# Attention block kernel: the second unit's Q and K row moves go from SyncE's DMA queue, whole, to GpSimd's, in two sets of head positions

## What was changed

Unit 1's twelve moves leave SyncE's queue. GpSimd issues them instead, as 24 moves of 64 KB: head positions 0 and 2 (g = 0) of Q as soon as Q is written, those of K as soon as K is written, and then positions 1 and 3 (g = 1) of Q and of K. Each kind and set has a semaphore of its own. TensorE waits for set 0 ahead of the max matmuls of position 0 (slot 0) and for set 1 ahead of those of position 1 (slot 3). ScalarE's writes of unit 2's QE and KE still wait for both sets of their kind. The thresholds of the old semaphores of unit 1's tile fall by one unit. The rest of the kernel is as it was.

```diff
--- before.py
+++ after.py
@@ -325,6 +325,7 @@
         s_ones = sem("s_ones")
         s_first = {kind: [[sem(f"s_first_{kind}{g}{h}") for h in range(2)] for g in range(len(FIRST_HEADS))]
                    for kind in "qk"}
+        s_second = {kind: [sem(f"s_second_{kind}{g}") for g in range(2)] for kind in "qk"}
         s_e, s_d1, s_sc = sem("s_e"), sem("s_d1"), sem("s_sc")
         s_whi, s_wlo = sem("s_whi"), sem("s_wlo")
         s_st, s_ag, s_eps, s_rstd, s_xh = (sem(n) for n in ("s_st", "s_ag", "s_eps", "s_rstd", "s_xh"))
@@ -401,6 +402,9 @@
                 if 4 * b + o == 0:
                     if j in (0, 1, 2) and s == 0:
                         wait_first_rows(pe, j)
+                elif 4 * b + o == 1:
+                    if k in (0, 3):
+                        wait_second_rows(pe, j)
                 elif k == 0:
                     wait_rows(pe, b, o)
                 wait_emptied(pe, ring_before[entry])
@@ -597,6 +601,9 @@
                 if 4 * b + o == 1:
                     for g in range(len(FIRST_HEADS)):
                         wait_first_rows(act, g, kind)
+                elif 4 * b + o == 2:
+                    for g in range(2):
+                        wait_second_rows(act, g, kind)
                 else:
                     wait_rows(act, b, o - 1, kind)
             nc.scalar.activation(E[:, 0, :], PJ[fill % 2][:, :], ACT.Identity, bias=bcol[:, bi, f:f + 1])\
@@ -841,6 +848,8 @@
             if k % 3 == 2 and o >= 0:
                 pool_mask(pool, b, o, k)
             for kind, arg, fill, oo in ended(o, k, last):
+                if kind in "qk" and 4 * b + unit_of(oo, arg) == 1:
+                    second_shuffles(pool, kind, fill)
                 pool_aux(pool, b, kind, arg, fill, oo)
             if final and k == POOL_W[0]:
                 pool_residual(pool, 0, 0)
@@ -875,13 +884,35 @@
 
             f, bb = o % 4, o // 4
             for kind in kinds:
-                eng.wait_ge((s_q if kind == "q" else s_k)[f], 96 * (b + bb + (f > 0)))
+                eng.wait_ge((s_q if kind == "q" else s_k)[f], 96 * (b + bb + (f > 1)))
 
         def wait_first_rows(eng, g, kinds="qk"):
 
             for kind in kinds:
                 for h in range(2):
                     eng.wait_ge(s_first[kind][g][h], 48 * (FIRST_HEADS[g][1] - FIRST_HEADS[g][0]))
+
+        def wait_second_rows(eng, g, kinds="qk"):
+
+            for kind in kinds:
+                eng.wait_ge(s_second[kind][g], 96)
+
+        def second_heads(pool, kind, g):
+
+
+            E, S, parts = (QE, QS, (0, 1, 0)) if kind == "q" else (KE, KS, (0, 0, 1))
+            for r, part in enumerate(parts):
+                for h in range(2):
+                    pool.dma_start(S[64 * h + 16 * r:64 * h + 16 * r + 16, 1, g::2, :].bitcast(F32),
+                                   E[64 * h + g:64 * h + 64:2, part, :].bitcast(F32)).then_inc(s_second[kind][g], 16)
+
+        def second_shuffles(pool, kind, fill):
+
+            pool.wait_ge(s_pjf[fill % 2], fill // 2 + 1)
+            second_heads(pool, kind, 0)
+            if kind == "k":
+                for later in "qk":
+                    second_heads(pool, later, 1)
 
         def first_head(eng, kind, j, h, halves=(0, 1)):
 
@@ -946,7 +977,7 @@
                 sp_max_rows(sp, b, 2 * o + 2)
             early = [] if 4 * b + o == 0 and k == 0 else ended(0, 0, last) if 4 * b + o == 0 and k == 1 else []
             for kind, arg, fill, oo in early + (ended(o, k, last) if 4 * b + o or k else []):
-                if kind in "qk":
+                if kind in "qk" and 4 * b + unit_of(oo, arg) > 1:
                     sp_heads(sp, b, kind, unit_of(oo, arg), fill)
             if k == 11 and not first:
                 sp_store_ao(sp, b, o - 1)
```

## The computation

```python
def attention(x, Wq, bq, Wk, bk, Wv, bv, Wo, bo):      # b, l, d = 4, 512, 512; h, hd = 32, 16
    q = (x @ Wq.T + bq).reshape(b, l, h, hd).transpose(0, 2, 1, 3)
    k = (x @ Wk.T + bk).reshape(b, l, h, hd).transpose(0, 2, 1, 3)
    v = (x @ Wv.T + bv).reshape(b, l, h, hd).transpose(0, 2, 1, 3)
    scores = jnp.einsum('bhqd,bhkd->bhqk', q, k) / math.sqrt(hd)
    causal = jnp.tril(jnp.ones((l, l), bool))
    att = jax.nn.softmax(jnp.where(causal, scores, -jnp.inf), axis=-1)
    out = jnp.einsum('bhqk,bhkd->bhqd', att, v).transpose(0, 2, 1, 3).reshape(b, l, d)
    return out @ Wo.T + bo

h = layernorm(x) * (1 + ca) + sa
x = x + ga * attention(h, ...)
h = layernorm(x) * (1 + cb) + sb
x = x + gb * (h @ W_base.T + b_base + routed_experts(h))
```

## The kernel as it stood

| | before |
|---|---|
| median of three runs | 564.72 us |
| profiled execution, its own time | 567.0 us |
| its span in the profile | 565.3 us |
| PE busy | 520.3 us (92%) |
| DVE busy | 452.4 us (80%) |
| ACT busy | 311.2 us (55%) |
| POOL busy | 188.3 us (33%) |
| DMA moved | 61.96 MB |

### Its profile

One profiled execution on the slowest core, in us unless ns is written; L12 is line 12 of the kernel. 1 busy time (PEld: TensorE's weight loads), 2 busy tenths in 40 slices (PEclk: granted clock), 3 DMA queues, 4 the chain that ended last, 5 costly groups with the idle time before them and its releaser, 6 DMA issues.

```text
span 565.3 us, 12782 instructions
## 1 busy us (share of the span) xinstructions
PE 520.3 (92%) x4556; PEld 363.6 (64%) x4556; DVE 452.4 (80%) x1495; ACT 311.2 (55%) x611; POOL 188.3 (33%) x368
## 2 busy tenths in 40 slices
PE   2778899999999999999999999999999898999995
PEld 0466675666666567667666677754555576878884
DVE  4768789899988988998998888797754778688754
ACT  6711467676666766765767666675764342324140
POOL 2250143422323623232262323226627751423200
PEclk9999699999999999999999999997989978999998
DMA  8728533683772947638285494586684723305022
GB/s 274 270 90 114 76 41 75 136 114 60 95 92 45 120 122 101 84 59 111 57 99 83 57 133 64 77 159 163 228 281 107 200 91 63 123 4 156 13 75 75
DMA packets 47061, 61.96 MB, mean 110 GB/s; under 512 B 8820, under 2 KB 24500, under 8 KB 46998
## 3 DMA queue, kind: packets, MB, share of 16 engines
q1 hardware_dynamic: 43702, 50.91, 49.0%
q0 software_dynamic: 3296, 10.23, 5.1%
HBM read 26.91 MB, written 8.66 MB: 63 GB/s over the span
## 4 chain that ended last, share of the span: by engine, by line
PE 69%; DVE 8%; ACT 4%; issue 4%; DMA 3%; POOL 2%; SPq 2%; ACTq 0%; DVEq 0%
PE bank L486 14%; PE bank L1068 12%; PE bank L465 11%; PE bank L409 9%; PE bank L490 9%; PE bank L425 6%; DVE bank L696 3%; PE bank L476 2%; ACT PR L650 2%; PE bank L1061 2%; DMA raw_wb<-in_WbT 1%; PE bank L1114 1%; DMA KS<-KE 1%; PE bank L448 1%; SPq L916 1%
## 5 line engine op out<-in xcount | busy, mean ns | idle before, releaser
L696 DVE CUSTOM_DVE_ANT_0 bank<-bank,tri 128x512 f32<-128x512 f32 (+3 forms) x512 | 241.3, 512 | 39.0 <-PE bank L409 35.1
L650 ACT ACTIVATE PR<-bank 128x512 f32<-128x512 f32 (+1 forms) x384 | 192.1, 528 | 81.2 <-PE bank L425 77.5
L815 POOL TENSOR_SCALAR_AFFINE_SELECT PR<-PR 128x256 f32<-128x256 f32 x256 | 98.2, 419 | 260.9 <-ACT PR L650 260.9
L409 PE MATMUL bank<-KS,QS 48*128 48x512 f32 (+3 forms) x512 | 142.4, 338 | 8.6 <-DVE MB L696 3.5
L425 PE MATMUL bank<-QS,KS 50*128 50x512 f32 (+3 forms) x512 | 137.4, 352 | 1.8 <-ACT PR L650 1.6
L486 PE MATMUL bank<-HT,WQ 64*128 64x512 f32 (+1 forms) x372 | 108.6, 400 | 2.4 <-DVE HT L1579 2.3
L486 PE MATMUL bank<-HT,WK 64*128 64x512 f32 (+1 forms) x372 | 107.6, 399 | 0.0
L409 PEld LDWEIGHTS bank<-KS,QS 48*128 48x128 f32 x512 | 87.7, 189 | 30.1 <-issue 13.6
L425 PEld LDWEIGHTS bank<-QS,KS 50*128 50x128 f32 x512 | 81.7, 189 | 16.4 <-ACT PR L650 9.6
L465 PE MATMUL bank<-PR,V 128*17 128x512 f32 (+3 forms) x1024 | 83.9, 447 | 0.0
L696 DVE DVE_READ_ACCUMULATOR2_ANT MB<- 128x1 f32 x512 | 71.7, 140 | 0.0
(11 more groups left out here) (137 smaller groups left out, 559.5 us busy)
## 6 DMA issues: line engine op xcount, KB each, us to landing
QS<-QE SPq DMA_DIRECT2D x90, 128.0 KB, 4.5
KS<-KE SPq DMA_DIRECT2D x90, 128.0 KB, 6.5
ao_dram<-AO SPq DMA_DIRECT2D x16, 256.0 KB, 3.5
AON<-ao_dram POOLq DMA_DIRECT2D x4, 1024.0 KB, 6.3
wm_late<-in_wmod POOLq DMA_DIRECT2D x8, 512.0 KB, 7.6
X<-in_x SPq DMA_DIRECT2D x16, 256.0 KB, 4.7
out<-T SPq DMA_DIRECT2D x16, 256.0 KB, 2.0
XH<-in_x SPq DMA_DIRECT2D x3, 1024.0 KB, 7.1
```

The lines of the kernel that those rows point to most:

```text
L409: mm = nc.tensor.matmul(MX[ring_bank[entry]][:, off:off + n], QS[rows(h, 48), f, j, qb * 128:(qb + 1) * 128], KS[rows(h, 48), f, j, 0:n], ...
L650: nc.scalar.activation(PR[:, gi, 2 * h + jj, FILL_OFF[s]:FILL_OFF[s] + n], ST[h][:, 0:n], ACT.Exp, scale=HD ** -0.5).then_inc(s_ex[h], 1)
L696: last = nc.vector.tensor_tensor_reduce(out=bank_[:, off:off + n], in0=bank_[:, off:off + n], in1=tri[:, L - n:L], scale=1.0, scalar=NEG, ...
L815: last = nc.gpsimd.affine_select(out=part, in_=part, compare_op=ALU.is_ge, fill=0.0, base=0, pattern=[[0, 2], [1, 128]], channel_multiplie ...
```

## Measured

Faster: a run takes 0.52% less time than it did.

| | median | lowest and highest | runs |
|---|---|---|---|
| before | 567.85 us | 562.41 to 571.38 | 20 |
| changed | 564.20 us | 562.04 to 572.26 | 20 |

The three runs of before that the prediction had are the first three of these twenty. The ratio is 0.9948, with a 95% interval of 0.9926 to 0.9971: the change makes the kernel 0.5% faster, 1.6 to 4.2 us, about 2.9 us. Both kernels scatter by more than that from execution to execution, so one profiled span (566.8 us after, 565.3 us before) says nothing of the difference; the stretch around the change does.

The account below looks back on a forecast made before the run. Ahead of unit 0's first slot the prediction took the row moves, spaced by SyncE's queue, to bound the kernel. Its terms summed to 1 to 1.8 us saved, say 1.5, giving 563.1 us as likeliest, range 559.5 to 565.6.

Parts of the forecast that it names:

- TensorE's idle time at slot 0 goes: At unit 0's slot 0: set 0 lands by about 51 us, so TensorE's 1.79 us of idle time go.
- VectorE's maxima, forecast up to 1.8 us earlier: VectorE, full from 58 to 65 us, was to start its maxima up to 1.8 us earlier.
- GpSimd issues 64 KB at the price of 32 KB: Ahead of slot 0: at 0.48 us each, GpSimd's 24 issues take 11.4 us, from 42.5 to 54.0.
- The way to slower: GpSimd's issue costs by size, 0.96 us each; set 1 is issued only at 65.5 us; chance of slower 0.12.
- Its 572 us: Kernel time if issue cost follows size and ScalarE's KE write and exponentials slip by about 10 us.
- Set 1 of K lands only about 1 us earlier than the whole did: Set 1 of K lands about 2 us after its issue, near 56 us, only about 1 us earlier than the whole.
- ScalarE, which needs that set before it writes KE, gets back about 1 us: ScalarE must still wait for set 1 of K before KE and the first exponentials; it gets back about 1 us.
- TensorE then soon waits for exponentials: Behind slot 0, TensorE soon waits for ScalarE's exponentials; no separate size was given.
- The clock falls all the same: Behind the hole, TensorE's clock was expected still to fall to 0.50, as from 60 to 65 us before.
- The 2 to 3 us for a clock that holds: Behind the hole: if TensorE's clock holds instead of falling, another 2 to 3 us go.

## Review

### Why the prediction was right

The main cause is the earlier start of the second unit's max matmuls on the first set of rows, which feeds VectorE, the engine that is full right behind. Times inside a trace are told from a mark, ScalarE's write of unit 2's QE, which stands right behind the projections' end. Before the change TensorE's first such matmul came 1.08 and 1.75 us after the mark in two traces, because it waited for all of the unit's rows (the profile names nothing for this stop, but ScalarE's wait for the last of these rows ended at 57.25 and TensorE started at 57.26); after it, 0.19 us ahead of the mark in both. VectorE's first maximum moved with it, from 1.59 and 2.25 us after the mark to 0.34 us in both. From there VectorE works 8.7 us without a stop in all four traces, so what it starts earlier it also ends earlier. From the mark to ScalarE's next write of QE, one unit later, TensorE also has a stretch at half clock, of 6.8 or 10.2 us by the execution. Of the two traces before, the one with 6.8 us took 31.95 us from mark to mark; the two of the changed kernel, both with 6.8 us too, took 30.88 and 30.77 us.

A copy of the changed kernel in which TensorE waits for both sets at slot 0 puts the start back to 0.88 us after the mark, with a wait of 0.91 us for the last K rows, and reads 0.9981 (0.9950 to 1.0013) of the time before instead of 0.9952 (0.9911 to 0.9994). Those intervals overlap; that the start carries the gain is shown by the traces and not by these times. At equal half-clock stretch an earlier start is worth about 0.8 us per microsecond: 1.1 us against the trace before that had the short hole (TensorE's idle time at slot 0), and by that rate (1.75 + 0.19) x 0.84 = 1.6 us, an estimate, against the one with the long hole.

Point by point:

- **TensorE's idle time at slot 0 goes, 1.79 us in the trace at hand.** It went. Its size was one execution's: in another execution of the unchanged kernel the hole is 1.11 us. VectorE's maxima, forecast up to 1.8 us earlier, came 1.2 to 1.9 us earlier.
- **GpSimd issues 64 KB at the price of 32 KB, 0.48 us.** Measured 0.50 us, and 0.50 us for 128 KB as well. The way to slower, an issue in proportion to size, is refuted; with it there would have been about 23 us of issues (24 at 0.96 us) instead of the 11.9 measured. Its 572 us also counted a slip of about 10 us as some 7 us, without saying why.
- **Set 1 of K lands only about 1 us earlier than the whole did.** Right: about 13.7 us after the first Q move was issued, against 14.7 us.
- **ScalarE, which needs that set before it writes KE, gets back about 1 us.** Not borne out. Its wait is 1.06 and 0.39 us in two traces before, 0.53 us and none in two after, and it writes KE 1.74 and 1.07 us after the mark before, 1.21 and 0.59 us after the mark with the change. The changed trace that writes KE at 1.21 us is 1.2 us quicker from mark to mark than the trace before that writes it at 1.07 us, so this wait is not what carries the gain.
- **TensorE then soon waits for exponentials, so part of the gain is given back.** Right: 1.20 and 1.84 us of new idle time a few matmuls later. It costs little, as VectorE is the engine that is full in that stretch (5.00 of 5 us from 60 to 65), and the matmuls for its next maxima are done by then.
- **The clock falls all the same.** Right: TensorE fell to half clock behind slot 0 in all eight traces. The 2 to 3 us for a clock that holds were had in none; 6.8 us of half clock instead of 10.2 us is worth about 0.8 us.
- **Whether the change shortens that stretch is open.** Both traces of the changed kernel have 6.8 us, and of the unchanged kernel one has 6.8 and one 10.2 us. Eight matmuls put into the hole of the unchanged kernel, so that TensorE doesn't stop, left it at 10.2 us; that speaks against a stop at slot 0 as the reason, but not against the earlier start of VectorE's work.

The size: 1.5 us were forecast as the likeliest, and about 2.9 us were measured, with an interval from 1.6 to 4.2 us; in a repeat with twelve executions the means were 1.3 us apart. The traces account for 1.1 to 1.6 us, all of it in the one unit: the unit behind takes 23.45 to 23.49 us in every trace, and from there to the end the changed kernel took 453.1 and 452.5 us against 453.0 and 451.9 us before. The rest isn't settled, and the clock is the nearest candidate. The mean granted clock was 0.970 and 0.972 with the change and 0.969 and 0.968 in two samples of the unchanged kernel. Among the 52 executions of those two samples 0.001 of mean clock goes with about 0.5 us, so by this estimate the difference would go with 0.5 to 1.5 us. Whether it is the change's own or chance no run shows: the kernel with whole moves in GpSimd's queue, which stops at slot 0, had 0.970 as well.

The forecast time came close partly by luck. It started from 564.72 us, the median of three executions that were low ones among the twenty (567.85 us), and forecast too small a gain; the two errors work against each other in the time, 563.1 us against a measured 564.2 us. From 567.85 us the same gain would have given about 566.3 us. (564.72 less 1.5 is 563.2; the forecast's 563.1 is 0.1 us lower.)

The two halves of the change were also tried apart. GpSimd's queue alone, with whole moves, gives 0.9959 (0.9925 to 0.9993), and its trace keeps a hole of 1.02 us: whole, the 1.57 MB take 14.7 us from either queue. Its ratio says a gain of 2.3 us and the means of all executions 0.8 us, and its trace, with the start 0.98 us after the mark, shows no way to more than a small part of it; that stays open. The Trainium skill, "DMA: Bandwidth & Descriptors", section "Issuing engines are not separate DMA queues", says that moves from different engines end on the same 16 DMA engines and that issuing them elsewhere saves only the sequencer's time. The traces agree for whole moves: from the first issue to the last row it is 14.7 us in either queue, though GpSimd had issued them all after 6.1 us and SyncE after 8.7 us. The two sets alone, in SyncE's queue, are a loss: 1.0085 (1.0048 to 1.0123). There the 24 issues at 0.63 us last until 60.2 us, and the small transfers of the softmax maxima stand behind them; TensorE waits 4.49 us for those, although its first max matmul was not held up. So, by the traces, the split has the gain, and the other queue is what makes the split affordable.

### What to carry to other kernels

Where a consumer works through a tile piece by piece, cut the transfer by the order of use and give each piece its own semaphore: here the last rows landed only 1 us sooner, but the first matmul no longer waited for them. Count the issues that this adds to the queue, and look at what stands behind them in it: 24 issues at 0.63 us and more held up 8 KB transfers, for which TensorE then waited 4.49 us. And when single executions differ by more than the change, read the stretch from mark to mark, and only between traces with the same granted clock in it.

### What the runs showed of the hardware

- The cost of an issue on GpSimd hardly depends on the size: 0.48 us for 32 KB, 0.50 us for 64 KB and 0.50 us for 128 KB. For SyncE it was 0.63 us for 64 KB, so here GpSimd's queue was the quicker to issue. The Trainium skill, "DMA: Bandwidth & Descriptors", section "Issuing engine by pattern", calls the sync and scalar path generally faster; for the issue of these moves the trace shows the opposite, and the landing of a 64 KB move took 2.4 to 2.5 us from GpSimd and 2.5 to 2.6 us from SyncE, about the same.
- The busy share of the DMA engines doesn't tell how fast bytes move: the twelve whole moves from GpSimd's queue show shares of 0.97 and 1.00 at 150 and 120 GB/s, and the 24 half moves 0.40 at 137 GB/s. That packets of large moves queued behind each other spend their time waiting is the likely reason, and not shown.

```profile
50.00:55.00 5.00, 4.62 (x40) 3.69 (x40) 4.23 (x19) 0.69 (x3) 0.22 (x1) 1.00 1.00 120
```

```profile
50.00:55.00 5.00, 5.00 (x48) 4.22 (x46) 4.05 (x18) 0.00 (x0) 5.00 (x11) 1.00 0.40 137
```

The first line is the window from 50 to 55 us of the kernel with whole moves in GpSimd's queue, the second that of a second trace of the changed kernel: length, busy time (x count) of TensorE, its weight loads, VectorE, ScalarE and GpSimd, then granted clock, DMA share and GB/s.

- The places and lengths of TensorE's half-clock stretches vary between executions of the same kernel: behind slot 0 of the unchanged kernel 10.2 us in one and 6.8 us in another, and extra ones from 34 to 38 us and 44 to 48 us in the second. The Trainium skill, "TensorE: Matmul & The Clock Gate", section "Part 1: The HAM clock gate (the "warmup" mystery)", calls the number of matmuls at low clock at a kernel's start "run-variable" for one and the same kernel. The two traces show such a variation in the middle of a kernel.
